# Second cross attention: three key tiles per step, key projections ahead of the scores

**Trace summary.** How to read it: one execution, slowest core, us unless ns; L and a number is a source line. 1 busy time by engine, 2 the same in 40 slices (tenths; PEclk the granted TensorE clock), 3 DMA queues, 4 the chain that set the end, 5 groups by cost and what they waited for, 6 DMA issues and landing times. The chain is left out here.

```text
span 4599.8 us, 69819 instructions
## 1 busy us (share of the span) xinstructions
PE 4145.5 (90%) x22142; PEld 2171.4 (47%) x22142; DVE 2855.1 (62%) x3533; ACT 2434.1 (53%) x4394; POOL 2890.9 (63%) x1636
## 2 busy tenths in 40 slices
PE   6999598989889896997999999999999999999973
PEld 2333365655556563333445454454544545444431
DVE  4888586877868694885554555555555555555406
ACT  1466375655657572463555555555555555555530
POOL 0000486777768681001788888888888888878870
PEclk8899799999999997898999999999999999999986
DMA  0000100000000000001000000000000000000000
GB/s 17 3 3 2 38 6 21 6 21 19 7 25 1 24 1 10 1 1 33 2 3 2 3 2 3 3 3 3 1 3 3 3 3 1 3 3 1 1 0 10
DMA packets 19991, 34.43 MB, mean 7 GB/s; under 512 B 3884, under 2 KB 12717, under 8 KB 19518
## 3 DMA queue, kind: packets, MB, share of 16 engines
q1 hardware_dynamic: 19646, 29.98, 2.1%
HBM read 29.44 MB, written 0.52 MB: 7 GB/s over the span
## 5 line engine op out<-in xcount | busy, mean ns | idle before, releaser
L1320 POOL TENSOR_TENSOR xat_p_sum<-xat_p_sum,xat_p_full 128x1024 f32<-128x1024 f32 x768 | 1836.3, 2391 | 227.2 <-ACT xat_p_full L1270 189.4
L1361 DVE TENSOR_REDUCE xat_part<-xat_ring 128x2 f32<-128x1024 f32 (+1 forms) x815 | 933.8, 1181 | 550.4 <-PE xat_ring L1139 547.5
L1270 ACT ACTIVATE xat_p_full<-xat_sc 128x512 f32<-128x512 f32 (+1 forms) x1632 | 870.4, 594 | 727.2 <-PE xat_sc L1179 691.0
L1165 PE MATMUL xat_acc<-xat_p_full,xat_v 128*64 128x512 f32 (+1 forms) x3264 | 792.0, 605 | 0.0
L1178 PE MATMUL xat_sc<-xat_q_hh,xat_k_hl 128*128 128x512 f32 (+1 forms) x1632 | 777.0, 476 | 15.2 <-ACT xat_p_full L1270 13.6
L1179 PE MATMUL xat_sc<-xat_q_lm,xat_k_h 128*128 128x512 f32 (+1 forms) x1632 | 645.5, 396 | 0.0
L1178 PEld LDWEIGHTS xat_sc<-xat_q_hh,xat_k_hl 128*128 128x128 f32 (+1 forms) x1632 | 303.4, 186 | 302.2 <-issue 156.4
L2052 POOL TENSOR_TENSOR loc_weights_n<-loc_probs,loc_rinv 128x512 f32<-128x512 f32 (+1 forms) x384 | 346.4, 923 | 155.4 <-DVE loc_rinv L2201 155.4
L1165 PEld LDWEIGHTS xat_acc<-xat_p_full,xat_v 128*64 128x64 f32 (+1 forms) x3264 | 197.1, 136 | 368.5 <-issue 289.8
L1179 PEld LDWEIGHTS xat_sc<-xat_q_lm,xat_k_h 128*128 128x128 f32 (+1 forms) x1632 | 305.3, 187 | 83.0 <-issue 45.4
L1358 DVE TENSOR_TENSOR xat_k_hl<-xat_ring,xat_k_up 64x512 fp32r<-64x512 f32 (+1 forms) x195 | 131.5, 674 | 341.6 <-ACT xat_k_hl L1243 341.6
(11 more groups left out here) (419 smaller groups left out, 7091.8 us busy)
## 6 DMA issues: line engine op xcount, KB each, us to landing
loc_w_part<-in_L_ffn_w SPq DMA_DIRECT2D x18, 512.0 KB, 3.6
loc_w_o<-in_L_ffn_wo SPq DMA_DIRECT2D x6, 512.0 KB, 3.6
xat_ctxT<-in_ctxT SPq DMA_DIRECT2D x12, 256.0 KB, 2.7
xat_w_qk<-in_L_xattn_wqk SPq DMA_DIRECT2D x16, 128.0 KB, 2.0
loc_w<-in_L_ffn_w SPq DMA_DIRECT2D x6, 341.0 KB, 2.9
loc_w<-in_L_ffn_w SPq DMA_DIRECT2D x6, 192.0 KB, 2.4
L_xattn_keys<-in_ctxT SPq DMA_DIRECT2D x4, 256.0 KB
loc_rope<-in_rope SPq DMA_DIRECT2D x1, 1024.0 KB
```

Of the source, the lines that this page charges most:

```text
L1165: last = pe.matmul(acc[h * GROUP:(h + 1) * GROUP, :], v[0:size, t, e * GROUP:(e + 1) * GROUP], p_full[0:size, (e * NT + t) % RING, cols(h) ...
L1270: act.activation(p_full[0:size, at_.buffer(t), cols(h)], sc[0:size, n % 3, :], ACT.Exp, scale=GROUP ** -0.5).then_inc(S["exp_done"], 1)
L1320: pool.tensor_tensor(p_sum[:, e, :], first_in, p_full[:, at_.buffer(t), :], ALU.add)\
L1361: ins = dve.tensor_reduce(part[:, 2 * t:2 * t + 2, c], slot[:, :, 0:chunks[c][1]], AX.X, ALU.max)
```

**Starting point.**

| what | value |
|---|---|
| time, median of three runs | 4589.14 us (4583.35 to 4604.32) |
| profiled execution, its own time | 4601.56 us |
| span in its profile | 4599.8 us |
| TensorE busy over the span | 4145.5 us (90%) |
| VectorE, ScalarE, GpSimd busy | 2855.1, 2434.1, 2890.9 us |
| L1270, exponential of 128x512, mean | 594 ns |
| L1361, maximum over 128x1024, mean, from 2800 to 4200 us | 1221 ns |
| L1320, additions of GpSimd from 2800 to 4200 us | 481 (472 + 9), 49 per head |

**Task.**

```python
def _L1_xattn_ref(x, context, Wq, Wk, Wv, Wo, bo):
    B, N, D_MODEL, H, DH = (2, 256, 128, 16, 64)
    SCALE = DH ** (-0.5)
    b, n, _ = x.shape
    m = context.shape[1]
    q = (x @ Wq).reshape(b, n, H, DH)
    k = (context @ Wk * SCALE).reshape(b, m, H, DH)
    v = (context @ Wv).reshape(b, m, H, DH)
    scores = jnp.einsum('bihd,bjhd->bhij', q, k)
    attn = jax.nn.softmax(scores, axis=-1)
    out = jnp.einsum('bhij,bjhd->bihd', attn, v)
    out = out.reshape(b, n, H * DH)
    return out @ Wo + bo
```

**Modification.** Steps are of three tiles, 17 in a head. K moves from after the third score to the front of its step, and Q and K items are copied by ScalarE ahead of the step's exponentials. K items stand in steps 0 to 4, 6 to 8, 10 to 12, 14 and 15; the four M of a chunk stand in the step after its K, two ahead of the weighing and two behind it. V, U and Y items move to other steps. There are nine buffers of exponentials for six. VectorE starts on a key's low half when the copy of its upper half is there, without waiting for that of the other half.

```diff
     order = [*range(OWN, NCH), *range(OWN)]
-    pairs = [range(j, min(j + 2, NT)) for j in range(0, NT, 2)]
-    NJ = len(pairs)
+    triples = [range(j, min(j + 3, NT)) for j in range(0, NT, 3)]
+    NJ = len(triples)
...
     N_SUM = NT - 2
-    RING = 6
+    RING = 9
...
+            keys_at = dict(zip(order, (0, 1, 2, 3, 4, 6, 7, 8, 10, 11, 12, 14, 15)))
             if ends:
-                steps[4 if sums else 1][post] += [("U", 0, 0)]
+                steps[6 if sums else 1][post] += [("U", 0, 0)]
             if fills and sums:
                 steps[0][pre] += [("Q", 0, 0)]
-                for n, c in enumerate(order):
-                    steps[n if c >= OWN else 2 * c + 2][pre] += [("K", c, 0)]
-                maxima = [("M", c, m) for c in order for m in range(NTOK // 2)]
-                for j in range(1, NJ - 1):
-                    here = {4: 1, 6: 1}.get(j, 2) if j <= 6 else -(-len(maxima) // (NJ - 1 - j))
-                    for k in range(here):
-                        steps[j][mid if j == 4 or k >= 2 else post] += [maxima.pop(0)]
-                assert not maxima
+                for c, j in keys_at.items():
+                    steps[j][pre] += [("K", c, 0)]
+                    places = ((j, post), (j + 1, mid)) if c == order[-1] else ((j + 1, mid), (j + 1, post))
+                    for n, (at_step, k) in enumerate(places):
+                        steps[at_step][k] += [("M", c, 2 * n + m) for m in range(2)]
                 steps[NJ - 1][post] += [("T", 0, 0)]
             if ends:
-                steps[6 if sums else 4][post] += [("Y", 0, 0)]
+                steps[10 if sums else 4][post] += [("Y", 0, 0)]
             if fills and sums:
...
-                at_step = min(v + 3, NCH + 1) if not sums else 2 * v + 3 if v < V_EARLY else 2 * (v - V_EARLY) + 5
+                if not sums:
+                    at_step = min(v + 3, NCH + 1)
+                else:
+                    at_step = (PER * v + PER - 1) // 3 + 2 if v < V_EARLY else (6, 10, 11)[v - V_EARLY]
                 steps[at_step][pre] += [("V", v, 0)]
             self.sums, self.fills, self.ends, self.values = sums, fills, ends, values
             self.place, self.freed, self.copied = {}, [], []
...
-                return (self.e * NT + t) % RING
+                return t % RING
 
             def shown(self, k):
 
...
                         pe.wait_ge(S["ring_free"], at_.free_through(last_in))
+                        if last_in >= 0 and part.kinds[last_in] == "K":
+                            upper = sum(k in "QK" for k in part.kinds[:last_in + 1])
+                            pe.wait_ge(S["hi_done"], at_.heads(NCH + 1, NCH + 1 + upper))
                     if kind == "Q":
                         pe.wait_ge(S["w_odd" if nxt else "w_even"], at(at_.i, 16, 16 * ((at_.head + 1) // 2 + 1)))
                         for h in range(2):
...
@@ -1180,9 +1184,9 @@
                       .then_inc(S["s_ps"], 1)
 
                 for j, (pre, mid, post) in enumerate(part.steps):
-                    scores = [2 * t + h for t in pairs[j] for h in range(2)] if part.sums else []
+                    scores = [2 * t + h for t in triples[j] for h in range(2)] if part.sums else []
                     for it in pre:
-                        if it[1] == "Q" or not scores:
+                        if it[1] in "QK" or not scores:
                             item(*it)
                     if part.sums and j == 0:
                         pe.wait_ge(S["copy_done"], at_.heads(NCH, NCH))
@@ -1193,14 +1197,14 @@
                     for n in scores[:3]:
                         score(n)
                     for it in pre:
-                        if it[1] != "Q" and scores:
+                        if it[1] not in "QK" and scores:
                             item(*it)
                     for n in scores[3:]:
                         score(n)
                     for it in mid:
                         item(*it)
                     if j == 0 and part.ends:
-                        for t in pairs[-1]:
+                        for t in triples[-1]:
                             weigh(t, prev, -NT)
                     if part.sums and j >= 1:
                         if j == 1:
...
-                                       ACT.Copy)
+                                       ACT.Copy).then_inc(S["up_done"], 1)
                         act.activation(k_hl[0:GROUP, lo:lo + width], slot[0:GROUP, 0, 0:width], ACT.Copy)\
...
@@ -1253,36 +1257,42 @@
-                def weights(t):
-
-                    size = tiles[t][1]
-                    if t >= RING or part is not head_0:
+                def buffer_free(t):
+
+                    if t >= RING:
                         act.wait_ge(S["pv_done"], at_.heads(NT, t - RING + 1))
-                        if t >= RING:
-                            act.wait_ge(S["sum_done"], at_.heads(N_SUM, max(1, t - RING)))
-                        elif t == RING - 1:
+                        act.wait_ge(S["sum_done"], at_.heads(N_SUM, max(1, t - RING)))
+                    elif part is not head_0:
+                        held = NT - 1 - (NT - 1 - t) % RING
+                        act.wait_ge(S["pv_done"], at_.heads(NT, held - NT + 1))
+                        if held == NT - 1:
                             act.wait_ge(S["fold_done"], at_.heads(1, 0))
                         else:
-                            act.wait_ge(S["sum_done"], at_.heads(N_SUM, t - RING + 2))
-                    for h in range(2):
-                        n = 2 * t + h
-                        act.wait_ge(S["s_ps"], at_.heads(2 * NT, n + 1))
-                        act.activation(p_full[0:size, at_.buffer(t), cols(h)], sc[0:size, n % 3, :], ACT.Exp,
-                                       scale=GROUP ** -0.5).then_inc(S["exp_done"], 1)
+                            act.wait_ge(S["sum_done"], at_.heads(N_SUM, held - N_SUM))
+
+                def weights(n):
+
+                    t, h = divmod(n, 2)
+                    size = tiles[t][1]
+                    if h == 0:
+                        buffer_free(t)
+                    act.wait_ge(S["s_ps"], at_.heads(2 * NT, n + 1))
+                    act.activation(p_full[0:size, at_.buffer(t), cols(h)], sc[0:size, n % 3, :], ACT.Exp,
+                                   scale=GROUP ** -0.5).then_inc(S["exp_done"], 1)
 
                 for j, (pre, _, _) in enumerate(part.steps):
                     copies = []
-                    if part.sums:
-                        for it in pre:
-                            if it[1] == "Q":
-                                fill(*it)
-                        weights(pairs[j][0])
+                    scores = [2 * t + h for t in triples[j] for h in range(2)] if part.sums else []
                     for it in pre:
-                        if it[1] != "Q" or not part.sums:
+                        if it[1] in "QK" and scores:
                             fill(*it)
-                    if part.sums:
-                        for t in pairs[j][1:]:
-                            weights(t)
+                    for n in scores[:3]:
+                        weights(n)
+                    for it in pre:
+                        if it[1] not in "QK" or not scores:
+                            fill(*it)
+                    for n in scores[3:]:
+                        weights(n)
                     if part.ends and j == 0:
                         act.wait_ge(S["pv_done"], at_.heads(NT, 0))
                         act.wait_ge(S["o_done"], at_.heads(1, 0))
...
-                        if kind in "QK":
+                        if kind == "Q":
+                            dve.wait_ge(S["hi_done"], at_.heads(NCH + 1, NCH + 2))
+                        elif kind == "K":
                             hi += 1
-                            dve.wait_ge(S["hi_done"], at_.heads(NCH + 1, NCH + 1 + hi))
+                            dve.wait_ge(S["up_done"], at_.heads(NCH, NCH + hi))
                         else:
                             dve.wait_ge(S["ring_ps"], at_.shown(l + 1))
                         if kind == "Q":
```

More of the change, by code:

```diff
@@ L991, in cross_attention_stage @@
         names = ("consts", "set_up", "pool_set", "w_even", "w_odd", "wv_loaded", "wo_even", "wo_odd", "ctx_loaded", "ring_ps",
-                 "ring_free", "hi_done", "copy_done", "v_done", "top_done", "s_ps", "exp_done", "sum_done",
+                 "ring_free", "hi_done", "up_done", "copy_done", "v_done", "top_done", "s_ps", "exp_done", "sum_done",
                  "fold_done", "pv_done", "acc_free", "inv_done", "o_done", "y_sum")
@@ L1165, in weigh @@
                         last = pe.matmul(acc[h * GROUP:(h + 1) * GROUP, :], v[0:size, t, e * GROUP:(e + 1) * GROUP],
-                                         p_full[0:size, (e * NT + t) % RING, cols(h)], start=(t == 0),
+                                         p_full[0:size, at_.buffer(t), cols(h)], start=(t == 0),
```

(4 more changed lines are left out.)

**Predicted.** The prediction took TensorE to bound the kernel. Its terms summed as 4589 - 50 + 138 + 60 = about 4737 us, lowered to 4725 us for drain inside the same waits, range 4620 to 4825 us.

**Outcome.** Slower: a run takes 5.2% more time than it did.

The kernel after takes 4830.94 us (median of four runs, 4817.44 to 4838.03) beside 4590.16 us for the kernel before on the same runs: a ratio of 1.0517, 95% interval 1.0483 to 1.0551. It is slower by 5.2%.

What follows compares the result with a forecast made beforehand.

Steps and rivals of the forecast that it cites:

- TensorE sets the pace and each new wait is paid: Where the change acts, TensorE is busy 396.11 of 400 us at full clock; its new waits are paid in full.
- the key projection would wait for the reduction of the maxima ahead of it: Right behind two maxima, the key projection stalls for a two-slot ring: 1.1 to 1.2 us in 8 of 17 steps.
- this place costs 138 us: Key projection right behind two maxima on TensorE: ring stalls of 9.2 us a head, 138 us in 15 heads.
- copying the key ahead of the exponentials delays the fourth score, for 60 us: On ScalarE, key copies before exponentials hold up the fourth score 0.5 us or more in about 125 steps, 60 us.
- nine steps fewer give back 50 us: 17 steps a head instead of 26: fewer changes of matmul kind save 0.35 us per step, 50 us in 16 heads.
- part of the drain lies inside the same waits, and so 12 us come off: Part of TensorE's loss at changes of matmul kind lies inside the new waits, so 4725 us instead of about 4737 us.

**Why the direction was right and the size was not.**

The main cause of the slowdown is the place of the key projection at the front of its step, where it waits for a slot of a PSUM ring of two, and where its copies hold up the exponentials. With that alone put back behind the third score, the kernel took 4595.42 us, 0.9988 of the kernel before, against 1.0517 with it; and moved to the front alone, in the kernel before, it gave 1.0614. The forecast was 4725 us, in a range of 4620 to 4825 us; measured were 4831 us.

- **That TensorE sets the pace and each new wait is paid: right.** From 2800 to 4200 us it was busy 1384 us before and 1252 us after, with the same work per head; a head grew from 142.7 to 158.6 us.
- **That the key projection would wait for the reduction of the maxima ahead of it, eight times a head, for 1.1 to 1.2 us: right.** The trace of the kernel after has 120 such waits in the stage, eight in each of 15 heads, 1.04 us each. From start to start, 1.49 us pass where 0.33 us passed, 1.16 us more. The rows of the forecast give 1.06 us of this, to the end of the reduction; the last 0.10 us, until the projection starts, was in its figure but in none of its rows. The slot is released only when the reduction is through, and TensorE doesn't go round a matmul that waits: the scores behind it had their data. The Trainium skill says so of TensorE ("PSUM — Partial Sum Buffer", Engine vs sequencer instructions): its matmuls start and complete in program order. The trace agrees: the scores behind the key projection all start after it.
- **That this place costs 138 us: too small; this is a term that was mis-sized.** With K at the front on TensorE alone, and the exponentials first on ScalarE, the ratio was 1.0409, so the place on TensorE is worth 4.21 points, 193 us. The ring waits that the forecast counted are 125 us of recorded waiting. Not counted was what stands beside them. Maxima wait for the low half of the key, which frees their slot later: 39.1 us of such waits in the stage against 10.3 us with the projection put back. And TensorE is busy for 32 us more: the record of the key projection alone grew from 1.02 to 1.12 us, as its first weight load is no longer hidden behind scores (0.1 us, 13 times, 15 heads: 20 us), and 6 us are lost to a lower clock. No run took these apart.
- **That copying the key ahead of the exponentials delays the fourth score, for 60 us: right.** It measured 50 us, give or take 20: 1.0517 against 1.0409 with the exponentials first. The forecast's own times, 2.84 us for the end of the first exponential and 2.40 us for TensorE, give 0.44 us a step; the trace has 0.44 us in the mean, 123 times.
- **That nine steps fewer give back 50 us: right as a saving, wrong in effect; this is the second step that failed.** With the key projection put back, the kernel of three-tile steps came to 0.9988 of the kernel before, 5 us, and its interval reaches to none. The saving is there: over the stage TensorE is busy 35 us less although it loses 20 us more to a lower clock, so 54 us less at an equal clock. Against it stand 37 us of new waits, of four maxima in the last key step with a ring of two slots and of maxima behind a reciprocal of 3.36 us on VectorE, and the 20 us of the clock, which falls to its lower level behind these very waits (17 times in the stage for 4 before). The ten runs with the projection put back have a mean granted clock of 0.940, the thirteen of the kernel before 0.945. The forecast counted what fewer steps remove and left out that the same items now stand closer to each other. The nine buffers, the earlier low half and the places of the values were not tried one by one.
- **That part of the drain lies inside the same waits, and so 12 us come off: not borne out.** Nothing came off; the key projection's record grew in its new place.

So three sizes missed to the same side: 45 us of a saving that was not kept, 55 us of costs beside the ring wait, and the 12 us taken off; the order on ScalarE, forecast 10 us too high, went the other way. With measured terms the sum is 4590 - 5 + 193 + 50 = 4828 us; as these are differences between one kernel and the next, they must add up to the whole and are no check of it. How the cost divides between TensorE's order and ScalarE's depends on which is changed first.

Moving the maxima ahead of the last weighed tile, with K still at the front, took away 134 us of waits, the key projection's 125 us among them, and brought the kernel to 1.0326, 88 us less. That shows the wait directly as a cost. The rest went into longer records of TensorE, which was busy for 48 us more.

**What to carry to other kernels.**

An item that needs a slot of a short ring wants other work of the same engine between itself and the items that filled the ring; here three scores of 1.50 us hid a reduction of 1.18 us, and moving one projection ahead of them, on both engines, cost 5%. Count, for each item moved, when its slot comes free and which work stands behind it in the queue. A saving per step is only kept if the items that are spread over fewer steps still find their slots free. And look at the granted clock behind the longest waits: here it fell behind some of them, and each such fall cost another 1.7 us.

**What the runs showed that was not expected.**

The multiply of VectorE behind the reciprocal, 128x512 from two SBUF tensors, took 0.69 us at its shortest in both kernels, 1.39 us at the median before, and 2.84 us at the median after; with K put back behind the third score it was 1.31 us. The timeline of the kernel after has one beside an addition of GpSimd:

```profile
3371.33 2.84 DVE L1394 TENSOR_TENSOR xat_o<-xat_o_raw,xat_inv 128x512 f32<-128x512 f32 x1
```

```profile
3371.22 2.40 POOL L1330 TENSOR_TENSOR xat_p_sum<-xat_p_sum,xat_p_full 128x1024 f32<-128x1024 f32 x1 [0.83 <-ACT xat_p_full L1280]
```

The multiply starts 0.11 us after the addition and ends 0.55 us after the addition's end at 3373.62: it looks as if it did most of its work only then. That agrees with the Trainium skill ("GPSIMD Engine Reference", Key points), where GpSimd shares its SBUF interfaces with VectorE and contends with its instructions that have two SBUF inputs. If so, how long the multiply takes hangs on when it meets the additions, and a change of order moved it by 1.4 us. No run here isolates it.
